# The order of two kinds of indirect scatters on GpSimd: all row pieces of the last clip ahead of the first expert tiles' scatters

### Which function is being tuned?

```python
x = x + _L0_conv_ref(_ln_c(x), L0_conv_W_weight)   # 5 taps over frames, softmax weights per pixel
t = _to_tokens(x)
t = t + _L0_ffn_ref(_ln_t(t), Wr, W1, W2)
# _L0_ffn_ref, for each token:
#   probs = softmax(xf @ Wr); w, idx = top_k(probs, 2); gates[idx] = w
#   sum over experts e of gates[e] * (gelu(xf @ W1[e]) @ W2[e])      W1 128x512, W2 512x128
x = _from_tokens(t, x)
```

### What was edited?

GpSimd's scatters of the last clip and of tiles 0 to 7 get another order. Before, ten pieces are written, and then the two scatters of one tile come ahead of each three pieces (tiles 0 to 5); tiles 6 and 7 follow the last piece. After, all 26 pieces are written first, and then the scatters of tiles 0 to 7. The wait for the second rows (`choice` with q = 1) stays ahead of the fourteenth piece. Nothing else differs.

```diff
-            lead, per = 10, 3
-            i = 0
-            for k, (q, j) in enumerate([(q, j) for q in range(2) for j in range(J2)]):
-                if j == 0:
-                    choice(CLIPS - 1, q)
-                if k >= lead and (k - lead) % per == 0:
-                    combine(i, i)
-                    i += 1
-                dispatch(1, j, q)
-            for r in range(i, UN):
+            clip(CLIPS - 1, 1)
+            for r in range(UN):
                 combine(r, r)
             with pool.Fori(1, ITERS) as it:
                 for r in range(UN):
```

### Where does the old version spend its time?

The page is one execution under the profiler, slowest core; times in us unless marked ns, Lnnn a source line. Parts: engine busy times, 40 slices in busy tenths (PEclk is TensorE's granted clock), DMA queues, the critical chain, the costliest instruction groups (busy, mean ns, idle before and its releaser), DMA issues.

```text
span 419.8 us, 9459 instructions
## 1 busy us (share of the span) xinstructions
PE 304.7 (73%) x2960; PEld 278.2 (66%) x2961; DVE 294.5 (70%) x555; ACT 190.5 (45%) x471; POOL 252.7 (60%) x228
## 2 busy tenths in 40 slices
PE   3769978797493550379476699999999999990451
PEld 2649968787483450269355598989989898990331
DVE  0298798999899939878433367887878788780563
ACT  2983365363454653236213165555656564650000
POOL 5000003887787877877777777777777777773000
PEclk9965595595686565579877699999999999996555
DMA  8950000111111241133222232333333323213999
GB/s 262 350 147 1 0 2 13 45 42 49 47 38 51 64 123 38 38 102 92 75 59 65 67 95 83 101 87 90 88 88 86 85 77 88 76 50 94 292 284 251
DMA packets 49668, 39.70 MB, mean 95 GB/s; under 512 B 6048, under 2 KB 44450, under 8 KB 49648
## 3 DMA queue, kind: packets, MB, share of 16 engines
q1 hardware_dynamic: 39376, 21.77, 20.0%
q0 software_dynamic: 7040, 13.10, 9.4%
q10 hardware_dynamic: 3232, 4.59, 3.4%
HBM read 22.08 MB, written 18.27 MB: 96 GB/s over the span
## 4 chain that ended last, share of the span: by engine, by line
PE 40%; DVE 26%; issue 10%; POOL 7%; ACT 5%; SPq 4%; DMA 4%; POOLq 1%; ACTq 0%; DVEq 0%
DVE pr L722 6%; PE ps L524 6%; PE ps L602 5%; PE ps L603 5%; PE ps L604 5%; PE ps L617 5%; PE ps L616 5%; PE ps L618 5%; SPq L288 4%; POOL expert_rows L340 4%; POOL slot_rows L314 3%; PE ps L591 3%; ACT junk L388 2%; DVE xh L761 2%; DMA w2hi<-expert_rows 2%
## 5 line engine op out<-in xcount | busy, mean ns | idle before, releaser
L314 POOL DMA_INDIRECT slot_rows<-rows,idx x98 | 121.7, 1242 | 91.5 <-DVE idx L812 61.9
L340 POOL DMA_INDIRECT expert_rows<-pr,xa x112 | 124.9, 1115 | 37.2 <-issue 33.2
L467 ACT ACTIVATE pr<-ps,zscale 128x1024 f32<-128x1024 f32 x58 | 64.6, 1114 | 92.0 <-PE ps L604 92.0
L616 PE MATMUL ps<-w2hi,pr 128*128 x448 | 81.2, 224 | 0.0
L617 PE MATMUL ps<-w2lo,pr 128*128 x448 | 80.9, 223 | 0.0
L618 PE MATMUL ps<-w2hi,pr 128*128 x448 | 80.6, 223 | 0.0
L916 DVE TENSOR_SCALAR pr<-pr,hscale 128x1024 f16<-128x1024 f32 x57 | 43.0, 755 | 52.3 <-PE ps L618 52.3
L918 DVE SCALAR_TENSOR_TENSOR pr<-pr,hscale 128x1024 f16<-128x1024 f32 x57 | 73.2, 1284 | 2.0
L604 PE MATMUL ps<-pr,w1lo 128*128 128x256 f16 x232 | 67.8, 292 | 0.0
L603 PE MATMUL ps<-pr,w1hi 128*128 128x256 f16 x232 | 67.7, 292 | 0.0
L602 PE MATMUL ps<-pr,w1hi 128*128 128x256 f16 x232 | 67.6, 291 | 0.2 <-DVE pr L912 0.2
(11 more groups left out here) (141 smaller groups left out, 427.6 us busy)
## 6 DMA issues: line engine op xcount, KB each, us to landing
xa<-slot_rows SPq DMA_DIRECT2D x59, 130.0 KB, 2.2
big<-expert_rows SPq DMA_DIRECT2D x9, 448.0 KB, 6.8
x_all<-in_x SPq DMA_DIRECT2D x3, 784.0 KB, 15.3
big<-in_L_ffn_W ACTq DMA_DIRECT2D x1, 2048.0 KB, 13.0
out<-x_all SPq DMA_DIRECT2D x4, 490.0 KB, 6.8
expert_rows<-pr,xa POOLq DMA_INDIRECT x112, 2.3
slot_rows<-rows,idx POOLq DMA_INDIRECT x98, 2.5
out<-x_all SPq DMA_DIRECT2D x3, 392.0 KB, 7.1
```

Source lines behind the costliest of these rows:

```text
L314: nc.gpsimd.indirect_dma_start(slot_dram, bass.IndirectOffsetOnAxis(idx[b][:, j, q:q + 1], 0), rows[b][:, j, q, :], None).then_inc(s_sc[b] ...
L340: nc.gpsimd.indirect_dma_start(y_dram, bass.IndirectOffsetOnAxis(xg[r][:, u, C:C + 1].bitcast(U32), 0), ysb[r][:, u, :], None, bounds_chec ...
L467: nc.scalar.activation(hf[k].rearrange("p (u f) -> p u f", u=2), ps_h[k], ACT.Gelu, scale=zscale[:, 0:1]).then_inc(s_gelu, 1)
L616: nc.tensor.matmul(dst, hh, hi[c], start=(c == 0), stop=False)
```

### What were the times without the change?

| | |
|---|---|
| time, median of 3 runs | 422.62 us (422.56 to 422.66) |
| the profiled execution | 421.67 us, span 419.8 us |
| TensorE (PE) matmul busy | 304.7 us (73%), mean granted clock 0.788 |
| VectorE (DVE) busy | 294.5 us (70%) |
| GpSimd (POOL) busy | 252.7 us (60%) |
| L314, pieces of rows, x98 | 121.7 us busy, mean 1242 ns |
| L340, scatters of tiles, x112 | 124.9 us busy, mean 1115 ns |
| stretch 204 to 225 us | PE busy 13.89 us, granted clock 0.75 |
| stretch 225 to 244 us | PE busy 14.04 us, granted clock 0.74 |
| stretch 244 to 300 us | PE busy 54.21 us of 56, granted clock 1.00 |

### Did it help?

The kernel needs nearly the same time, 0.48% more.

The changed kernel takes 424.68 us (median of 20 executions, 422.99 to 425.25), against 422.56 us for the kernel before (20 executions, 420.75 to 424.20): a ratio of 1.0048, 95% interval 1.0035 to 1.0060. It is slower by 2.1 us or 0.48%. The profiled execution took 424.46 us, with a span of 422.5 us.

A forecast was written before the change was run, and what follows sets the result against it. GpSimd was taken to bound the kernel until 243 us, then TensorE: tile 8 at 224.2 us, six tiles in 17.2, loop start 1.0, restart 2.7, so tile 14 comes 1.8 us later; 424.4 us, range 422.9 to 426.8.

The forecast's parts named there:

- That GpSimd's order sets the time here, and in full: From 197 to 243 us the path runs through GpSimd; TensorE never lacks tiles behind 243.3 us, so its loss reaches the end.
- the earlier last pieces buy nothing: At the end of the last clip: finishing its pieces earlier gains nothing, since tile 16 waits for tile 8's pair anyway.
- That pieces get faster when VectorE is idle: On GpSimd after 202.77 us: twelve pieces find VectorE idle and take 0.96 us each, with 0.30 us between two.
- The turn of tile 8: On TensorE: first pair begins at about 217.9 us, second scatter at 219.2, tile 8 turned at about 224.2 us.
- The restart at 1.2 GHz: On TensorE at tile 8: after 25 us of idling it comes back at half speed, which costs 2.7 us.
- The start of the loop's pass: In TensorE's loop at tile 8: its start, until now hidden in a wait, adds up to 1.0 us.
- The sum: At tile 14 on TensorE: turned at 245.1 us, 1.8 us later than before, with the kernel at 424.4 us.
- The other way: On TensorE: clock back at once and loop start hidden; tile 14 turned at 241.4 us, kernel 420.7 us.

### Why was the prediction right?

The main cause: GpSimd has the same work, but TensorE's wait for it is now one long wait, and TensorE comes out of it six tiles behind. The new order lets TensorE stop for 25.7 us ahead of tile 8, where the old one stopped it for 2 to 4 us ahead of each of tiles 8 to 13. These are stops of the old order, the longest and one other, ahead of tiles 8 and 13:

```profile
203.40 0.38 PE L591 MATMUL ps<-ident,xa 128*128 128x128 f16 x4 [3.88 <-DMA xa<-slot_rows]
...
238.89 0.59 PE L591 MATMUL ps<-ident,xa 128*128 128x128 f16 x4 [2.63 <-issue]
```

Behind the long stop six tiles take 20.3 us, not the 17.2 us of full pace (6 x 2.87): 1.8 us go to the restart at half clock and 1.3 us to the start of the loop's pass. These 3.1 us are more than the new order gains. Where both orders were made to start together, the new one would have turned tile 14 1.8 us earlier than the old one at full pace; the six tiles took 3.5 us over full pace there, and it was 1.7 us later. In the traces of the two kernels of the change tile 14 is turned at 245.93 us, not at 243.13, and from there every kernel measured here needs the same 176.5 to 177.2 us to the end of its span.

**That GpSimd's order sets the time here, and in full: right.** The prediction said that the path ran through GpSimd until 243 us, and that TensorE was never short of tiles afterwards, so that what is lost by tile 14 reaches the end. In the traces the turn of tile 14 came 2.8 us later and the end 2.7 us later. That the earlier last pieces buy nothing held too: tile 16 was turned 2.87 us behind tile 15 in both.

**That pieces get faster when VectorE is idle: right.** They were forecast at 0.96 us each and took 0.95 or 0.96 us. In the old order a piece that ran beside VectorE's second splitting operation, which reads two operands of SBUF, took longer. In the trace of before, GpSimd and then VectorE:

```profile
207.90 1.11 POOL L314 DMA_INDIRECT slot_rows<-rows,idx  x1 [0.31 <-issue]
209.32 1.72 POOL L314 DMA_INDIRECT slot_rows<-rows,idx  x1 [0.30 <-issue]
```

```profile
208.14 0.75 DVE L916 TENSOR_SCALAR pr<-pr,hscale 128x1024 f16<-128x1024 f32 x1 [3.89 <-PE ps L618]
208.93 1.28 DVE L918 SCALAR_TENSOR_TENSOR pr<-pr,hscale 128x1024 f16<-128x1024 f32 x1
```

The piece that began under the operation of 1.28 us took 1.72 us, 0.76 us more than one beside an idle VectorE; the operation still had 0.89 us to run. The Trainium skill, "SBUF — State Buffer", section "Who interferes with whom", says that a VectorE instruction with two SBUF inputs contends with a GpSimd instruction that reads SBUF, and calls the port pair that they share an exclusive lock. The 0.76 us of these rows agree with it; no run here tests the port by itself.

**The turn of tile 8: 1.4 us late.** It was forecast at 224.2 us and came at 225.63 us. The steps from the eleventh piece on were sized rightly, even a little high: 16 pieces in 20.6 us (20.9 forecast), and 4.74 us from the second scatter to the turn (5.0 forecast). What was wrong is where that part begins. In the trace after it begins 1.97 us later, before anything differs, because GpSimd was 1.9 us behind when the last clip began. The forecast took one execution's 197.02 us for the kernel's. With both orders made to start together behind TensorE's tile 4, the new order took 426.18 us and the old one 424.16 us, with intervals against the kernel before that do not meet (1.0037 to 1.0082 and 0.9997 to 1.0035). So the 2 us of the result are the order's in the main, and not this shift.

**The restart at 1.2 GHz: right in kind, sized too high.** The forecast was 2.7 us for it, half of the 5.4 us at half clock at the first start (the rows it read give 5.6). In the trace after, the first tile behind the stop took 4.7 us against 2.87, so 1.8 us; the granted clock was 0.50 while TensorE waited, 0.72 over its first 7 us of work and 1.00 from 232.5 us. In the five traces of this order without matmuls right ahead of tile 8 the first tile took 4.34 to 5.51 us, so the cost ranges from 1.5 to 2.6 us, and 2.7 lies beyond its upper end. The Trainium skill, "TensorE: Matmul & The Clock Gate", Part 1, says that "the default state is throttled, and activity releases the throttle", and that the point of release differs from run to run; the traces agree. That the restart is a price on the path, a run bears out: with matmuls whose result nobody reads running until tile 8 was in, the first tile took 3.05 us, and the kernel 424.01 us against 425.11 us for the same kernel without them. Their ratios to the kernel before are 1.0008 (0.9990 to 1.0026) and 1.0045 (1.0024 to 1.0066), so the size of the gain is loose, but by the medians two thirds of what the new order costs there is gone. The gain is bounded from behind: in that run the load of tile 10, behind a scatter that landed late, held TensorE again and took back 0.95 us.

**The start of the loop's pass: right in kind, sized too low.** It was forecast at up to 1.0 us, coming into the open; it did so at tile 11. The trace after has 0.93 us of waiting for nothing in the profile ahead of that turn, and tiles 11 and 12 followed after 3.97 and 3.04 us, 1.3 us more than twice 2.87. No run took this away alone, so its weight is read from the trace and not tested.

**The sum.** 1.8 us more were forecast for tile 14 and 424.4 us for the kernel; the medians are 2.1 us apart and the kernel takes 424.68 us. That this is so close is partly luck. In the trace the turn of tile 8 was 1.4 us later than forecast, the restart 0.9 us cheaper and the start of the pass 0.3 us dearer. The late start in that one trace is not the order's; without it these steps add up to 0.8 us and not to 1.8. With both orders started together the traces gave 1.7 us and the medians 2.0, as the first tile behind the stop cost more there (5.19 us) and the old order took less.

**The other way** was a clock that comes back at once and a hidden start of the pass, for 420.7 us. The clock stayed at half and the start was in the open. With unread matmuls ahead of tile 8 the first of the two is met, and that kernel took 424.01 us, still 0.56 us above the kernel before on the same chip (423.45 us).

What stays open: why GpSimd reaches the last clip at 181.5 to 182.0 us in two traces and at 183.2 to 183.7 us in six; and why the scatter ahead of tile 10's load landed after 4.1 us in the kernel with unread matmuls.

### What carries over to other kernels?

When the producer's work stays the same and only its order changes, ask how the consumer's waiting is spread. Many short stops cost little where the producer sets the pace anyway, and can hide the consumer's own overheads; one long stop moves a fixed backlog behind it, and adds a restart at half clock (1.5 to 2.6 us here) and every overhead that had been hidden.

Before a term is taken from one trace, see whether the same landmark stands at the same time in another trace: here it moved by 2 us, as much as the whole effect. Giving both variants the same wait at the point where they part makes them comparable.

### What did the runs show that was not expected?

A semaphore that GpSimd raises between two indirect scatters does not tell that its earlier scatters are done. In a kernel where TensorE waited for the one in front of the first tile's pair, it went on at 205.66 us; the pair began at 220.96 us, 15.3 us and a dozen pieces later. A semaphore raised by the landing of the scatters themselves let it go on at 221.82 us, 2.4 us behind the start of the last piece at 219.41 us.

Of a stop of 28 us only the end had to be filled. Unread matmuls of 5.99 us that ended 15.35 us ahead of the work left the first tile at 4.34 us, against 4.50 us without them; 5.03 us of them that ran right up to it brought 3.05 us.
